# Row maxima eight steps ahead of the scores, the shift one block later, and late query stacks through two banks

## What was changed

`AHEAD` goes from 10 to 8. The next head's shift comes after the fifth block of steps instead of the fourth, its copy on ScalarE after score 14 instead of 11, and the turned totals move the other way. The late stacks of the first attention go through banks 0 and 1 in turn, each waiting for the last but one copy only; those of the second use banks 0 and 2, with two maxima between stacks instead of one.

```diff
--- before.py
+++ after.py
@@ -45,7 +45,7 @@
 MAXW = BANK
 NMAX = TT * (S // MAXW)
 BLOCKS = ((0, 3, (-1,)), (3, 6, (0, 1)), (6, 8, (2,)), (8, 11, (3,)), (11, 14, (4, 5)), (14, 16, (6,)))
-AHEAD = 10
+AHEAD = 8
 LEAD = 1
 RING = 3
 MAX_RING = 4
@@ -102,11 +102,11 @@
             for head in range(H):
                 for n in range(SCORES):
                     order.append((head, n))
-                    if n == LEAD + 10 and head < H - 1:
+                    if n == LEAD + 13 and head < H - 1:
                         order.append((head + 1, SHIFT_AT))
                     if n == LEAD + 7 and head and head % HQ == 0:
                         order.append((head // HQ - 1, TOTALS_AT))
-                    if n == LEAD + 13 and head and head % HQ == 0:
+                    if n == LEAD + 10 and head and head % HQ == 0:
                         order.append((head // HQ - 1, TURNED_AT))
             return {what: place for place, what in enumerate(order)}
 
@@ -769,10 +769,10 @@
                     stack(0, 2, 1)
                     stack_shift(layer, 0)
                     for p in range(3, PAIRS):
-                        stack(0, p, 1)
+                        stack(0, p, (p + 1) % 2)
                 else:
                     for p in range(PAIRS):
-                        stack(1, p, p % 2)
+                        stack(1, p, p % 2 * 2)
                     stack_shift(layer, 0)
                 for h in range(H):
                     head(layer, h)
@@ -1608,9 +1608,9 @@
                                 mm(psum[:, mix_bank, T:2 * T], to_stack[:, 0, 0, :], to_stack[:, 0, 0:2, :])
                     if l == 2 and settle:
                         totals(layer, head // HQ - 1)
-                    if l == 3 and left >= 1:
+                    if l == 4 and left >= 1:
                         shift(layer, head + 1)
-                    if l == 4 and settle:
+                    if l == 3 and settle:
                         turn_totals(layer, head // HQ - 1)
 
             def stack_queries(layer, p, b):
@@ -1659,36 +1659,36 @@
                 stack_queries(0, 0, 0)
                 turn_output_weights()
                 pe.wait_ge(q_stacked, 1)
-                two_maxima(0, 0)
+                two_maxima(0, 0, 0)
                 join_value_weights(0)
-                two_maxima(0, 2)
+                two_maxima(0, 0, 2)
                 join_value_weights(1)
-                two_maxima(0, 4)
+                two_maxima(0, 0, 4)
                 turn_rows()
-                two_maxima(0, 6)
+                two_maxima(0, 0, 6)
                 turn_out_weights()
-                two_maxima(0, 8)
+                two_maxima(0, 0, 8)
                 join_weights(0)
-                two_maxima(0, 10)
+                two_maxima(0, 0, 10)
                 join_weights(1)
-                two_maxima(0, 12)
+                two_maxima(0, 0, 12)
                 pe.wait_ge(xo_sb, 3)
                 stack_queries(0, 1, 2)
-                two_maxima(0, 14)
+                two_maxima(0, 0, 14)
                 stack_queries(0, 2, 1)
-                two_maxima(1, 0)
-
-            def two_maxima(head, k):
+                two_maxima(0, 1, 0)
+
+            def two_maxima(layer, head, k, aside=0):
                 for i in range(2):
-                    maxima(0, head, k + i)
+                    maxima(layer, head, k + i, aside=aside)
 
             def later_maxima():
 
                 for p in range(3, PAIRS):
                     if 2 * p - 4 < AHEAD:
-                        two_maxima(1, 2 * p - 4)
-                    pe.wait_ge(q_stacked, p)
-                    stack_queries(0, p, 1)
+                        two_maxima(0, 1, 2 * p - 4)
+                    pe.wait_ge(q_stacked, p - 1)
+                    stack_queries(0, p, (p + 1) % 2)
                 pe.wait_ge(q_stacked, PAIRS)
 
             def attention(layer):
@@ -1696,23 +1696,22 @@
                 if layer == 0:
                     first_maxima()
                 else:
-                    busy(2, 3)
+                    busy(1, 3)
                     stack_queries(1, 0, 0)
-                    stack_queries(1, 1, 1)
+                    stack_queries(1, 1, 2)
                     pe.wait_ge(q_stacked, PAIRS + 1)
-                    for k in range(NMAX):
-                        if k == 1:
+                    for j in range(PAIRS):
+                        if j == 0:
 
                             pe.wait_ge(q_split, 2 * DC)
-                        if k == PAIRS - 1:
+                        if j == PAIRS - 2:
 
                             pe.wait_ge(q_stacked, 2 * PAIRS)
-                        maxima(1, 0, k, aside=ASIDE if k >= PAIRS - 1 else 0)
-                        if 2 + k < PAIRS:
-                            pe.wait_ge(q_stacked, PAIRS + k + 1)
-                            stack_queries(1, 2 + k, k % 2)
-                    maxima(1, 1, 0, aside=ASIDE)
-                    maxima(1, 1, 1, aside=ASIDE)
+                        two_maxima(1, 0, 2 * j, aside=ASIDE if j >= PAIRS - 2 else 0)
+                        if 2 + j < PAIRS:
+                            pe.wait_ge(q_stacked, PAIRS + j + 1)
+                            stack_queries(1, 2 + j, j % 2 * 2)
+                    two_maxima(1, 1, 0, aside=ASIDE)
                 pe.wait_ge(q_split, DC * (layer + 1))
                 pe.wait_ge(q_stacked, PAIRS * layer + 2)
                 busy(7, 1)
```

## The program it belongs to

```python
q = (query @ Wq).reshape(b, nq, H, HD).transpose(0, 2, 1, 3)
k = (key @ Wk).reshape(b, nk, H, HD).transpose(0, 2, 1, 3)
v = (value @ Wv).reshape(b, nk, H, HD).transpose(0, 2, 1, 3)
attn = jnp.einsum('bhqd,bhkd->bhqk', q, k) * SCALE
attn = jax.nn.softmax(attn, axis=-1)
x = jnp.einsum('bhqk,bhkd->bhqd', attn, v)
x = x.transpose(0, 2, 1, 3).reshape(b, nq, H * HD)
return x @ Wo + bo
```

## Baseline

| | us |
|---|---|
| median of 3 runs | 662.2 (659.68 to 664.45) |
| the profiled execution, its own time | 660.6 |
| its span | 658.9 |
| TensorE busy | 634.5 (96%) |
| VectorE busy | 504.3 (77%) |
| ScalarE busy | 412.5 (63%) |
| VectorE, 512 maxima of line 1057 | 317.0 |
| ScalarE, 512 exponentials of line 712 | 272.1 |
| VectorE busy from 390 to 500 us, of 110 | 107.56 |
| ScalarE busy from 390 to 500 us, of 110 | 98.91 |
| TensorE busy from 390 to 500 us, of 110 | 109.76 |
| VectorE waits for the end of the two attentions (line 1086) | 33.1 |

### Profiler output for the unedited kernel

One profiled execution on the slowest core, in us unless ns is written; L12 is line 12 of the kernel. 1 busy time (PEld: TensorE's weight loads), 2 busy tenths in 40 slices (PEclk: granted clock), 3 DMA queues, 4 the chain that ended last, 5 costly groups with the idle time before them and its releaser, 6 DMA issues.

```text
span 658.9 us, 15202 instructions
## 1 busy us (share of the span) xinstructions
PE 634.5 (96%) x5985; PEld 441.9 (67%) x5985; DVE 504.3 (77%) x999; ACT 412.5 (63%) x787; POOL 49.7 (8%) x96
## 2 busy tenths in 40 slices
PE   7999999899999999998999999999999989999997
PEld 6888887555555555545667655555555466789997
DVE  4565677789999999905548999999999055877884
ACT  3323322378998999882422898889989722356562
POOL 3000000000010011000000010000100700000000
PEclk9999999989999999998999999999999998899999
DMA  7485587522333436894000233423420020115520
GB/s 231 157 299 197 210 280 203 100 49 60 88 83 64 98 73 132 175 286 93 0 1 1 49 84 64 99 60 86 89 58 2 21 77 1 58 50 181 191 96 16
DMA packets 40024, 68.57 MB, mean 104 GB/s; under 512 B 12176, under 2 KB 23064, under 8 KB 36888
## 3 DMA queue, kind: packets, MB, share of 16 engines
q1 hardware_dynamic: 39960, 67.68, 38.2%
HBM read 50.50 MB, written 17.04 MB: 102 GB/s over the span
## 4 chain that ended last, share of the span: by engine, by line
PE 88%; DVE 6%; ACT 4%; issue 1%; POOL 0%; DVEq 0%; POOLq 0%
PE psum L1349 85%; ACT pbuf L712 2%; DVE mx L1057 1%; PE psum L1377 1%; ACT qst L755 1%; DVE stats L921 1%; DVE x L1130 1%; PE psum L1586 0%; PE psum L1412 0%; DVE arena L1207 0%; DVE w_rows L1280 0%; DVE y L950 0%; DVE pbuf L1167 0%; DVE f_w L1263 0%; ACT hT L657 0%
## 5 line engine op out<-in xcount | busy, mean ns | idle before, releaser
L1057 DVE TENSOR_REDUCE mx<-psum 128x1 f32<-128x512 f32 x512 | 317.0, 683 | 16.6 <-PE psum L1349 16.1
L712 ACT ACTIVATE pbuf<-psum 128x512 f32<-128x512 f32 x512 | 272.1, 606 | 36.0 <-PE psum L1349 27.6
L1349 PEld LDWEIGHTS psum<-qst,kst 50*128 50x128 f32 x1024 | 137.3, 186 | 89.1 <-ACT pbuf L712 68.5
L1349 PE MATMUL psum<-kst,qst 50*128 50x256 f32 x1024 | 194.4, 309 | 0.4 <-ACT qst L755 0.4
L1349 PE MATMUL psum<-qst,kst 50*128 50x256 f32 x1024 | 193.1, 311 | 1.7 <-ACT qst L755 0.7
L1349 PE MATMUL psum<-pbuf,vst 128*17 128x256 f32 x2048 | 149.1, 386 | 0.3
L1349 PEld LDWEIGHTS psum<-kst,qst 50*128 50x128 f32 x1024 | 138.3, 186 | 4.4 <-issue 1.5
L1349 PEld LDWEIGHTS psum<-pbuf,vst 128*17 128x17 f32 x2048 | 40.6, 96 | 39.9 <-ACT pbuf L712 1.7
L692 ACT ACTIVATE arena<-psum,zero_col 128x512 fp32r<-128x512 f32 x16 | 11.0, 690 | 43.6 <-PE psum L1349 43.6
L1349 PE MATMUL psum<-to_stack 128*128 128x512 f32 (+2 forms) x140 | 35.7, 384 | 0.5 <-ACT qst L755 0.2
L609 POOL COPY vst<-values 128x512 f32<-128x512 f32 x32 | 19.6, 613 | 215.8 <-PE psum L1349 113.9
(11 more groups left out here) (223 smaller groups left out, 838.4 us busy)
## 6 DMA issues: line engine op xcount, KB each, us to landing
k_parts<-arena SPq DMA_DIRECT2D x16, 1024.0 KB, 4.6
kst<-k_parts SPq DMA_DIRECT2D x64, 256.0 KB, 4.7
kst<-k_parts SPq DMA_DIRECT2D x64, 128.0 KB, 4.7
pbuf<-in_ctx SPq DMA_DIRECT2D x8, 512.0 KB, 5.2
expert_raw<-in_L_ffn_gate_w SPq DMA_DIRECT2D x4, 512.0 KB, 3.9
expert_raw<-in_L_ffn_up_w SPq DMA_DIRECT2D x4, 512.0 KB, 4.8
expert_raw<-in_L_ffn_down_w SPq DMA_DIRECT2D x4, 512.0 KB, 5.8
pbuf<-in_L_ffn_gate_w SPq DMA_DIRECT2D x4, 512.0 KB, 3.8
```

The costliest lines, as they stand in the source:

```text
L712: nc.scalar.activation(pbuf[:, g % NBUF, n % 2 * BANK:(n % 2 + 1) * BANK], ring_bank(place(layer, head, n)), ACT.Exp, scale=SCALE).then_in ...
L1057: nc.vector.tensor_reduce(mx[:, u % 2, slot:slot + 1], max_bank(k), AX.X, ALU.max).then_inc(max_part, 1)
L1349: return nc.tensor.matmul(o, lhsT, rhs, start=start, stop=stop, **k)
```

## Expected

VectorE was taken to set the pace inside both attentions. Savings of 2.2 (ends), 2.3 (second attention's start) and 1.1 us (first's start) summed to 5.6, less 0.2 for the later shift, giving 656.8 us, range 652.5 to 661.5.

## On the chip

Faster: a run takes 1.5% less time than it did.

The changed kernel takes 650.0 us (median of 6 runs, 649.8 to 651.1) against 660.5 us for the kernel before in the same job (6 runs, 655.8 to 664.5): ratio 0.985, interval 0.981 to 0.989. Beside the experiments the kernel before ran 45 more times, with medians of 660.0 and 659.8 us and a spread of 8 us; the changed kernel's six runs lie within 1.3 us.

A forecast was written before the change was run, and what follows sets the result against it.

The forecast's parts named there:

- the late stacks: Start of the first attention: two banks save 2.3 us, two more maxima inside the heads cost 1.2, net minus 1.1 us.
- the 5.4 forecast: Whole kernel: savings of 5.6 us, less 0.2 us taken back for the later shift.
- the rounds of the second attention: Start of the second attention: rounds of 1.33 instead of 1.10 us, twelve maxima in 8.0 instead of 10.3, minus 2.3 us.
- the ends of the attentions: End of each attention: 24 instead of 26 steps run without maxima behind, 1.1 us each, 2.2 us in all.
- the sum: Whole kernel: 2.2 at the ends, 2.3 at the second attention's start, 1.1 at the first's, together 5.6 us.
- taken as saturated all through the attentions: Inside both attentions: VectorE sets the pace, eight maxima taking 4.90 us, busy 107.56 of 110 us from 390 to 500.
- eight steps ahead instead of ten: Attentions: last maximum two steps later saves 1.1 us at each end; two more maxima inside the first's heads cost 1.2.
- the later shift: Head boundaries: ScalarE's copy one step instead of four before the next first score, mostly hidden, 0.2 us taken back.
- The worry: 30 head boundaries: round trip empties the ring, 0.4 us each, 12 us, giving 669 us; slower by over 1%: chance 0.05.

## Afterwards

### Why the time fell by twice what was forecast

**The main cause.** About half of the 10.5 us, and nearly all that came beyond the forecast, is time that TensorE no longer spends at half its clock. With fill matmuls in three waits (between the late stacks, between the attentions, in the linear attention) and nothing of the change, the kernel before went from 659.8 to 654.2 us, 5.6 us less. The other half is the query stacks: with that fill in the last two places, both stack parts of the change gave 650.4 us and the full change 650.7 us. Runs of equal mean clock say the same: at 0.995 the kernel before took 655.1 us (one run of 45) and the changed kernel 649.8 to 650.9 (five of six), about 5 us apart. The work saved, about 5 us, thus came near the 5.4 forecast, in part by luck: the rounds of the second attention gave 0.7 us more than forecast, the ends of the attentions 0.9 us less (1.3 instead of 2.2).

**Failed: the sum had no term for the clock.** The forecast let the late stacks cost only their own waits, 2.3 us. Before the change TensorE was busy 2.40 of 4 us at these waits, then ran from 131 to 138 us at half clock, and the second head's step took 12.17 us instead of 10.0. Keeping TensorE busy in the waits, without removing any, took 3.0 us off the first attention (176.25 to 173.24). The profile before had the signs. Its mean granted clock was 0.984, and VectorE, taken as saturated all through the attentions because it was busy 107.56 of 110 us from 390 to 500 us, was busy only 2.36 of the 4 us from 130 to 134.

The Trainium skill's page "TensorE: Matmul & The Clock Gate" (What's actually happening) says that the throttled clock is the default and that activity releases it. The traces agree in part. In the first attention a fall followed 2.40 of 4 us busy, and in the two profiled executions with fill, 4.00 of 4 us busy, there was none. They do not agree in the linear attention of the profiled execution with both stack parts: after a fall TensorE shows 5.00 of 5 us busy from 535 to 540 and from 540 to 545 us (its matmul ends are modelled), and the clock stayed at half until about 553. Under Terms the page gives the penalty as throttled time times one minus the ratio; by that 17.1 us at half clock would cost 8.5, an estimate, and 6.8 us would cost 3.4. Measured were 6.0 us (137.7 against 131.8) and 3.0 us. That other engines' waits cover the rest is likely, but no run shows it.

**Mis-sized: the rounds of the second attention.** Two maxima instead of one between two query stacks were forecast to lengthen a round from 1.10 to 1.33 us, by a pair of maxima that had taken 0.74 us. It stayed at 1.11: the four matmuls took 0.51 us, as the two of one maximum do. The price was read from head 0 of the first attention, whose neighbouring maxima lie in the same half of the partitions. Head 1 there, and head 0 here, alternate between the two halves, and four such matmuls take 0.51 us instead of 0.74. VectorE, with 9.87 us for 16 maxima, now sets the pace there. The part gained 3.0 us instead of 2.3 (53.14 against 56.11 us, both without a low clock). That matmuls in different row groups run concurrently is also what the Trainium skill's page "TensorE: Matmul & The Clock Gate" states (Packing small matmuls, The mechanism); 0.51 us for four, as for two, agrees.

**Mis-sized: the late stacks.** Two banks were forecast to bring the first score 2.3 us forward. With them alone, row maximum to first score went from 8.33 to 6.54 us, 1.8 us less, and the first attention lost 1.7 us beyond the clock. The chain still ends in stack, copy, stack, copy, with nothing between.

**Mis-sized: eight steps ahead instead of ten.** The two steps fewer at the end were forecast at 1.1 us per attention; they gave 0.67 and 0.66 (17.15 to 16.48 us and 17.08 to 16.42, from the last row maximum to the reciprocal). In the first attention this was lost again at the start: the first score came only 0.2 us earlier than with ten ahead, because it waits for the stacks, and VectorE, with two maxima fewer to do meanwhile, waited 1.73 us instead of 0.77. Against the kernel with both stack parts and ten ahead, the full change is 0.14 us longer in the first attention and 0.57 shorter in the second. With fill matmuls between the attentions and in the linear attention, the order inside the heads is worth nothing that the times can show (650.7 us with the new order, 650.4 with the old).

**Right: the later shift costs nothing.** The worry was that a copy only one step ahead of the next head's first score would empty the score ring, at 0.4 us a head. TensorE does wait for it, 0.2 us at each boundary, but the heads keep their period: 142.69 us before and 142.77 after for 14 heads of the second attention.

**What stays open.** Whether the clock falls at a given place differs from run to run of the same kernel. In the first attention the two banks make a fall less likely at most, they do not prevent it: of five profiled executions with them three had none, one had 3.4 and one 6.8 us at half clock. In the linear attention the kernel with both stack parts fell in six of ten runs by its times, and the changed kernel in none of six, with the same code there and the same 3.81 of 5 us of TensorE work before it. Without fill these two kernels differ by 6.1 us (656.2 against 650.0), so the order inside the heads may have kept the changed kernel out of these falls. It is not needed for that: the kernel with two banks alone had the old order and stayed at a mean clock of 0.992 or more in all nine runs. What decides this was not found. So the steadiness of the changed kernel's runs is measured, not explained. Its 10.5 us are about 5 us of work (1.7 + 3.0 + 0.4, from the parts at full clock) and about 5 us of falls avoided, some by the shorter waits, some perhaps by luck of timing.

### What to carry to other kernels

Before adding up waits, sum the time that TensorE spends at the lower clock, in stretches of a few microseconds, and look at how busy it was just ahead: a wait between short stages can cost as much again behind it. Compare parts of the execution between fixed events, with the low-clock time of each beside it, or a 3 us gain disappears behind a 6 us fall elsewhere (as the 3.0 us of the rounds did in a run of 658.8 us). Where a fall is suspected, fill matmuls in the wait are a quick test, and here they alone gained 5.6 us. One profiled execution without a fall does not show that a kernel has none.

### What the hardware showed

- A single wait need not be long. The fall in the first attention followed stacks with waits of at most 0.7 us on TensorE, busy 2.40 of 4 us.
- Time at half clock cost 0.35 to 0.48 us for each microsecond: 6.0 for 17.1 in the linear attention, 3.0 for 6.8 in the first attention, 1.6 for 3.4 between the attentions (54.79 against 53.15 us, the changed kernel without and with fill).
- After a fall in the linear attention the clock stayed at half for 17 us, although TensorE showed 5.00 of 5 us busy twice in a row.
- The same code had different time at half clock from execution to execution. In the first attention it was 3.4 or 6.8 us with one bank for the late stacks, and 0, 3.4 or 6.8 us with two; in the linear attention 0 or 17 us.
- Four matmuls of 50 rows that alternate between the halves of the partitions took 0.51 us, as long as two; four in the same half took 0.74.
